# Attention with interleaved feed-forward work: the values follow the scores, the background portion comes last in each period

### Which function is being tuned?

```python
xn = layernorm(x)                                  # x: (4, 4096, 1024)
# attention, 16 "heads" made by a plain reshape to (H, b, s, 64)
Q, K, V = [(xn @ W.T).reshape(16, b, s, 64) for W in (Wq, Wk, Wv)]
att = softmax(einsum('hbqd,hbkd->hbqk', Q, K))     # no scaling
out = einsum('hbqk,hbkd->hbqd', att, V).reshape(b, s, -1)
y = out + xn
y = (y - mean(y, (1, 2))) / sqrt(var(y, (1, 2)) + 1e-5)
# mixture of 8 experts, top 2, no activation between the two matrices
z = sum over e of gates[:, e] * ((xn @ w_in[e].T) @ w_out[e].T)
return x + y + z
```

### What does the change do?

In each period the values of the two preceding score tiles are computed directly after the new scores, and the background portion follows the values. "Behind" jobs stay at the end of the period, so they now follow the background portion without anything between. Waits, buffers and the programs of the other engines are the same.

```diff
             scores(i)
             scores(i + 1)
-            if job != running:
-                steps, running = job_steps(job), job
-            for _ in range(count):
-                next(steps)
             if i >= 2:
                 pe.wait_ge(S["exp"], i)
                 if p == 1 and pj > 0:
                     pe.wait_ge(S["bgfree"], JOBNO[("V", pj, 3)] + 1)
                 values(i - 2)
                 values(i - 1)
+            if job != running:
+                steps, running = job_steps(job), job
+            for _ in range(count):
+                next(steps)
             if behind:
                 for _ in job_steps(behind):
                     pass
```

### What did one profiled run look like?

The page is one execution under the profiler, slowest core; times in us unless marked ns, Lnnn a source line. Parts: engine busy times, 40 slices in busy tenths (PEclk is TensorE's granted clock), DMA queues, the critical chain, the costliest instruction groups (busy, mean ns, idle before and its releaser), DMA issues.

```text
span 3022.9 us, 72471 instructions; the slowest of 8 cores (3005.6 to 3022.9 us)
## 1 busy us (share of the span) xinstructions
PE 2875.1 (95%) x29570; PEld 1547.1 (51%) x29570; DVE 707.7 (23%) x1382; ACT 2016.9 (67%) x2101; POOL 172.7 (6%) x278
## 2 busy tenths in 40 slices
PE   4999999999999999999998999899999989999996
PEld 2555555555555555555555555555555545444443
DVE  2112121212121212121212121212121112444445
ACT  0787878787878787878686878787787877000002
POOL 2000000000000000000000000000000000000004
PEclk9999999999999999999999999999999999999998
DMA  9653554455445644463447253735263461001107
GB/s 178 111 86 77 98 107 81 83 96 109 77 86 88 117 70 93 83 120 64 91 76 136 52 102 67 145 66 96 58 117 81 75 153 30 28 29 56 60 1 247
DMA packets 79106, 271.05 MB, mean 90 GB/s; under 512 B 9920, under 2 KB 34496, under 8 KB 64192
## 3 DMA queue, kind: packets, MB, share of 16 engines
q0 software_dynamic: 36288, 182.52, 36.4%
q1 hardware_dynamic: 42496, 83.91, 8.5%
HBM read 411.14 MB, written 29.36 MB: 146 GB/s over the span
## 4 chain that ended last, share of the span: by engine, by line
PE 90%; DMA 4%; DVE 2%; issue 2%; ACT 1%; POOL 1%; ACTq 1%; SPq 0%; DVEq 0%; POOLq 0%
PE P_BG L244 32%; PE P_S L321 18%; PE P_OA L340 16%; PE P_S L393 10%; PE P_BG L301 8%; PE P_BG L285 4%; DMA yd<-y 2%; PE P_BG L393 2%; PE P_OA L393 2%; DMA yfin<-yd 1%; DMA W<-wq 1%; ACT PT L198 1%; PE P_BG L260 1%; DVE xnT L463 1%; ACTq L186 1%
## 5 line engine op out<-in xcount | busy, mean ns | idle before, releaser
L198 ACT ACTIVATE PT<-P_S 128x1024 bf16<-128x1024 f32 x2048 | 1989.5, 1022 | 544.4 <-PE P_OA L340 451.6
L244 PE MATMUL P_BG<-slab,slice 128*128 128x512 bf16 x4096 | 1032.4, 382 | 8.1 <-issue 0.3
L340 PEld LDWEIGHTS P_OA<-VB,PT 128*128 128x128 bf16 x16384 | 635.7, 97 | 256.6 <-issue 47.8
L340 PE MATMUL P_OA<-VB,PT 128*128 128x65 bf16 x16384 | 665.6, 193 | 42.2 <-DVE tmp L493 40.4
L244 PEld LDWEIGHTS P_BG<-slab,slice 128*128 128x128 bf16 x4096 | 335.0, 97 | 660.3 <-issue 374.5
L321 PE MATMUL P_S<-QA,KA 64*128 64x512 bf16 x2048 | 619.4, 383 | 12.3 <-DMA QB<-QA 7.2
L321 PE MATMUL P_S<-QB,KA 64*128 64x512 bf16 x2048 | 619.5, 383 | 0.6 <-ACT PT L198 0.4
L458 DVE CAST mst<-P_BG 128x512 bf16<-128x512 f32 x128 | 88.5, 692 | 1124.6 <-PE P_BG L244 1124.6
L393 PE MATMUL P_S<-mring,xnT 128*128 128x512 bf16 x1536 | 337.1, 379 | 1.0 <-DVE z L594 1.0
L217 ACT ACTIVATE wfin<-yfin,yab 128x1024 f32<-128x1024 bf16 x16 | 19.9, 1243 | 384.5 <-DMA yfin<-yd 275.3
L301 PE MATMUL P_BG<-xnT,W 128*128 128x256 bf16 x2048 | 248.4, 275 | 15.9 <-DMA W<-wq 8.5
(11 more groups left out here) (64 smaller groups left out, 712.1 us busy)
## 6 DMA issues: line engine op xcount, KB each, us to landing
slice<-win POOLq DMA_DIRECT2D x104, 1024.0 KB, 10.7
slab<-wout POOLq DMA_DIRECT2D x128, 512.0 KB, 14.2
xstage<-xb SPq DMA_DIRECT2D x32, 512.0 KB, 5.2
md<-mst SPq DMA_DIRECT2D x128, 128.0 KB, 10.2
mring<-md SPq DMA_DIRECT2D x8, 2048.0 KB, 9.9
QB<-QA SPq DMA_DIRECT2D x128, 64.0 KB, 6.9
xfin<-xb SPq DMA_DIRECT2D x16, 512.0 KB, 5.0
out<-ost SPq DMA_DIRECT2D x16, 512.0 KB, 4.8
```

The lines of the kernel that those rows point to most:

```text
L198: ac.activation(T["PT"][:, (i % NPT) * 1024:(i % NPT + 1) * 1024], T["pS"][i % 3][:, 0:1024], AF.Exp, bias=-EXPS).then_inc(S["exp"], 1)
L244: mm = pe.matmul(bank[:, 0:512], sl[:, kt * 128:(kt + 1) * 128], T["slab"][m % NSLAB][:, (kt % 4) * 512: (kt % 4 + 1) * 512], start=(kt == ...
L340: mm = pe.matmul(OA[:, qt * 66:qt * 66 + 65], T["PT"][:, (i % NPT) * 1024 + h * 512 + qt * 128: (i % NPT) * 1024 + h * 512 + (qt + 1) * 12 ...
```

### How long did it take before?

| what | value |
|---|---|
| median time (2 runs) | 3024.01 us (3021.38 to 3026.64) |
| profiled execution | 3024.43 us, span of its slowest core 3022.9 us |
| PE (TensorE matmuls) busy | 2875.1 us, 95% |
| ACT (ScalarE) busy | 2016.9 us, 67% |
| DVE (VectorE) busy | 707.7 us, 23% |
| share of PE in the chain that ended last | 90% |
| mean granted TensorE clock, by core | 0.987 to 0.990 |

### Faster or slower?

The edit cost 1.9% of the run time.

The changed kernel took 3086.7 us (median of 9 runs) where the kernel before took 3027.39 us (8 runs, new ones included). The ratio is 1.019, with a 95% interval of 1.0174 to 1.0206: slower by 1.9%, or 58 us (53 to 62 us). The profiled execution has a span of 3085.7 us on its slowest core, and the granted TensorE clock of the cores is 0.986 to 0.989 (0.987 to 0.990 before).

The account below looks back on a forecast made before the run. TensorE was taken to bound the attention stage, 2.21 us a period against 1.94 us of exponentials. Terms of 38 + 12 + 5 + about 9 = 64 us gave 3088 us, 8 in 10 between 3058 and 3120.

Parts of the forecast that it names:

- largest term: In periods 8, 16 and 24 emptying loses its cover: about 1.0 us of idle TensorE per place, 38 us in all.
- the store term: From block 9 on, seven waits on tmp behind the store of y, 1.67 us each, about 12 us.
- the last term: Attention stage: periods of four background matmuls (up to 10 us) and weight loads (0 to 30 us), together about 9 us.
- Plain periods: Periods of five background matmuls stay near 2.21 us; new neighbours on TensorE may expose weight loads, 0 to 30 us.
- ScalarE's rhythm: Two exponentials take 1.94 us; almost no slack in periods of four background matmuls (about 1.98 us), up to 10 us allowed.
- Jobs behind: Behind jobs lose the values that covered an emptying, and the next job gains: about +5 us net.
- The other side: TensorE's new order hides weight loads better, 0.05 us in each of 1024 periods: about 3025 us; no separate chance given.

### Why was the prediction right?

The prediction was 3088 us, from 3024 us before; measured were 3086.7 us against 3027.4 us. Its largest term held almost to the microsecond; the store term was too large by nearly half, and the last term had the right size partly for another reason than the one it gave most room to. That the total came within 1.3 us is in part luck: the loss forecast was 64 us and the one measured 58 to 59 us, and the kernel before measured 3.4 us more in the later runs than the 3024 us that the forecast started from.

**Main cause.** In three periods of a block of tokens (8, 16 and 24) a projection ends whole, and VectorE's program empties its bank before it normalises the attention output. As long as the values came last, they and the next background portion covered both. With the portion last, the emptying starts 0.17 us into the next period, the normalised tmp is done 1.45 us into it, and the values, which would start at 0.54 us, start at 1.60 us. Against the kernel before, where such a period took 2.29 us, it is 0.97 us longer in the mean. The waits of TensorE for tmp went from 7 to 46. The prediction counted 38 such places at 1.0 us, 38 us; there are 39 (of the seven places that it set aside for the store one does not exist, as the last block has no projection in period 8), and they measured 37.6 us: two small errors cancel. With only VectorE's two steps exchanged there, and TensorE's new order kept, the kernel took 1.0061 times the time of before (interval 1.0042 to 1.0080) instead of 1.019, and those periods fell to 1.9 us above the time of before. That is two thirds of the loss, shown by a run.

The Trainium skill, "DVE: scalar operands, raw-bit mode, write accounting and state across instructions", section "Flops that outlive an instruction", has the DVE's queue as one in-order queue. The trace agrees: in a period 17 the reciprocal, whose input had been ready since the period before, began at 742.00, only as the cast that started at 741.39 was ending.

**Plain periods.** The prediction said that nothing changes in them, and allowed 0 to 30 us for weight loads between new neighbours on TensorE. A period of five background matmuls took 2.21 us before and 2.20 us after, and over 500 periods without any of the named causes together took 0.9 us more. With VectorE's steps exchanged, and the values put back behind the portion in only 30 of 1024 periods (those with a job behind, and the seven that wait for the store), the whole kernel was at 1.0013 (0.9981 to 1.0045) of the time of before, and its plain periods again took 0.9 us more. The new neighbours cost nothing that can be seen. The idle time of the weight loads ahead of the values rose from 256.6 to 539.6 us on the page, which looks alarming and isn't: that of the background's loads fell from 660.3 to 298.4 us. Those loads overlap matmuls, and their idle time only moved.

**ScalarE's rhythm.** The prediction saw nearly no slack in periods of four background matmuls and allowed up to 10 us; it counted about 9 us for this and the weight loads together. Measured: 7.4 us in periods 39 to 59 of a block, which have such portions, and 2.1 us in the last block, which has nothing else. The two exponentials now start after the scores and take 1.94 us; after a period of 1.99 us the next pair is late and the following period grows from 2.21 to 2.28 us in the mean of 135. With exponentials cut to 896 of 1024 columns those periods went back to 2.21 us and the stage became 13.7 us shorter, of which these places make 12.2 us, more than the 9.5 us that they had lost. So the whole 9 us can be put down to ScalarE's pace, and nothing is left that would point at weight loads.

**The store.** The step that missed: from block 9 on the values of period 9 wait until the block before has been stored. The prediction had 7 waits longer by 1.67 us, 12 us; measured were 6.8 us, in the mean of the cores. The order of events was right: counted from the issue of the store, the scores of period 9 start 0.74 us later instead of 1.16 us, and their values are due 0.54 us behind them instead of 1.63 us, so TensorE arrives 1.5 us sooner. But the time for the store was taken as fixed, and from its issue to the reciprocal it measured shorter after the change. The kernel before, then the changed one, block 10 (SPq is the queue that issues the store):

```profile
1629.62 0.33 SPq L669 DMA_DIRECT2D yd<-y  x1
...
1637.35 0.18 DVE L490 RECIPROCAL r<-P_OA 128x4 f32<-128x4 f32 x1 [6.12 <-DMA yd<-y]
...
1638.18 1.04 PE L340 MATMUL P_OA<-VB,PT 128*128 128x65 bf16 x16 [5.45 <-DVE tmp L493]
```

```profile
1667.14 0.33 SPq L669 DMA_DIRECT2D yd<-y  x1
...
1674.25 0.18 DVE L490 RECIPROCAL r<-P_OA 128x4 f32<-128x4 f32 x1 [5.50 <-DMA yd<-y]
...
1675.08 1.03 PE L340 MATMUL P_OA<-VB,PT 128*128 128x65 bf16 x16 [6.59 <-DVE tmp L493]
```

Here it is 7.73 against 7.11 us; over the 56 such waits of the eight cores the mean is 6.78 against 5.83 us, 0.95 us less. 7 x (1.67 - 0.95) is 5 us, near the 6.8 us. That the change makes the store land sooner is not shown. The single times scatter from 3.3 to 12.1 us, and with the new order in the 39 periods alone, and the old one here, the mean was 6.02 us and the periods around the store took 7.4 us less than in the kernel before. With VectorE's steps exchanged in other places alone they took 5.4 us less than in the changed kernel. So this term wavers by as much as it measures, and why it came out smaller than predicted stays open.

**Jobs behind.** The prediction had +5 us net for the transposes and gate logits that stand at the end of a period: such a job now comes straight after the portion whose bank must be emptied first. The waits for VectorE to empty the bank ahead of T0 and G rose from 9.9 and 4.6 us to 17.1 and 8.7 us, those ahead of T1 fell from 9.3 to 1.2 us; the periods show +3.8 us. With the values put back behind the portion in the 23 periods with such a job (and in the seven that wait for the store, with VectorE's steps exchanged), the periods around such jobs took 5.0 us less than before instead.

**The other side.** The case against was an order that hides weight loads better, by 0.05 us a period. Over 500 plain periods took 0.9 us more, not 25 us less.

### What carries over to other kernels?

When two pieces of work change places on a full engine, look first at the helper that serves both: its fixed order was covered by one of the pieces, and what costs is the few places where two of its jobs meet, not the thousand plain periods. Exchange the helper's two steps along with the producer's order; here that made 1.9% of loss into 0.6%. And don't mix two orders in one loop with few buffers without asking what each switch does: with the old order put back only in the periods with four background matmuls, 180 of the switches between the two orders cost 0.48 us each, 86 us in all, more than the loss that it was to cure.

### What was not expected of the hardware?

After the long wait for the store TensorE runs at half clock for a while, before and after the change alike. The busy time by stretches of the kernel before (PEclk is the third figure from the end), across the wait's end and right behind it:

```profile
1638.00:1642.00 4.00, 3.82 (x25) 1.72 (x26) 0.53 (x3) 2.05 (x2) 0.00 (x0) 0.53 0.00 0
1643.00:1645.00 2.00, 2.00 (x24) 1.12 (x22) 0.00 (x0) 1.52 (x3) 0.00 (x0) 1.00 0.00 0
```

and in the changed kernel, across a wait of 0.99 us for tmp, and behind the wait of 6.59 us:

```profile
742.00:744.00 2.00, 1.18 (x20) 0.86 (x21) 1.09 (x5) 1.47 (x2) 0.00 (x0) 1.00 1.05 180
1675.00:1679.00 4.00, 3.92 (x25) 1.58 (x25) 0.49 (x2) 1.08 (x2) 0.00 (x0) 0.50 0.02 4
```

In the kernel before, behind its wait of 5.45 us:

```profile
1639.15 0.61 PE L321 MATMUL P_S<-QB,KA 64*128 64x512 bf16 x1
...
1639.56 0.63 PE L321 MATMUL P_S<-QB,KA 64*128 64x512 bf16 x1
...
1640.12 2.06 PE L244 MATMUL P_BG<-slab,slice 128*128 128x512 bf16 x5
```

Before the wait the granted clock was 1.00 (1631.5 to 1633 us); after 5.45 us of idling the granted clock is 0.53, so nearly all of that stretch is at the 1.2 GHz level, and five background matmuls take 2.06 us instead of 1.24 us. After 0.99 us of idling the clock stays at 1.00, 2.4 GHz. So the store's wait costs more than its idle time, and the 39 short waits cost just theirs. The Trainium skill, "TensorE: Matmul & The Clock Gate", section "The HAM clock gate", names these two levels and gives 426.7 ns from start to start for 512 columns when cold, 215.7 ns when warm. The trace is near both: the second pair of score matmuls began 0.41 us after the first behind the long wait, and 0.22 us after it in a plain period.
